# A graph network on one core: the last 48 steps of a layer pass each finish a node tile, and a step's span is 128 columns instead of 256

**Profile.** How to read it: one execution, slowest core, us unless ns; L and a number is a source line. 1 busy time by engine, 2 the same in 40 slices (tenths; PEclk the granted TensorE clock), 3 DMA queues, 4 the chain that set the end, 5 groups by cost and what they waited for, 6 DMA issues and landing times.

```text
span 8021.4 us, 121566 instructions
## 1 busy us (share of the span) xinstructions
PE 5334.4 (67%) x23909; PEld 4289.5 (53%) x23909; DVE 5348.8 (67%) x11628; ACT 1333.2 (17%) x5258; POOL 5733.3 (71%) x5860
## 2 busy tenths in 40 slices
PE   6300001777774777777777777777777777777777
PEld 5200001555553666666666666666666666666666
DVE  7800005888887777777777777777777777777777
ACT  1000001666661000010000010000100000100001
POOL 3877774777774777767777767777677777677775
PEclk7555555999997999999999999999999999999999
DMA  2000001333333333333333333333333333333333
GB/s 82 2 3 3 3 3 44 105 105 105 105 101 92 104 104 104 104 109 104 104 105 104 104 110 104 104 104 104 109 104 104 104 104 104 110 104 104 103 103 105
DMA packets 334006, 718.96 MB, mean 90 GB/s; under 512 B 118034, under 2 KB 172642, under 8 KB 333858
## 3 DMA queue, kind: packets, MB, share of 16 engines
q0 software_dynamic: 266240, 658.09, 28.7%
q1 hardware_dynamic: 67746, 60.66, 2.3%
HBM read 671.52 MB, written 46.84 MB: 90 GB/s over the span
## 4 chain that ended last, share of the span: by engine, by line
POOL 49%; issue 35%; PE 7%; DMA 3%; DVE 3%; ACT 1%; POOLq 1%; DVEq 0%; ACTq 0%; SPq 0%
POOL rows L333 41%; POOL RES L323 9%; PE psum L922 4%; PE psum L946 2%; DMA rows<-y_table,gidx_now 2%; DMA rows<-att_table,gidx_now 1%; ACT rows L417 1%; DVE onehot L638 0%; POOLq L328 0%; PE psum L855 0%; DVE ACC L651 0%; DVE X L807 0%; PE psum L844 0%; DMA RES<-score_table,RES 0%; DVE ybuf L501 0%
## 5 line engine op out<-in xcount | busy, mean ns | idle before, releaser
L333 POOL DMA_INDIRECT rows<-y_table,gidx_now x4160 | 3980.2, 957 | 1338.4 <-issue 1326.2
L922 PE MATMUL psum<-onehot,rows 128*128 128x256 f32 x16640 | 3853.3, 385 | 1263.5 <-DVE onehot L638 574.3
L922 PEld LDWEIGHTS psum<-onehot,rows 128*128 128x128 f32 x16640 | 3089.1, 191 | 1987.5 <-DVE onehot L638 1172.4
L651 DVE TENSOR_TENSOR ACC<-ACC,psum 128x512 f32 x4160 | 2852.5, 686 | 1137.0 <-PE psum L922 1120.1
L638 DVE TENSOR_SCALAR onehot<-iota_free,loc 128x256 f32<-128x256 f32 x4994 | 1813.6, 363 | 378.2 <-issue 362.6
L323 POOL DMA_INDIRECT RES<-score_table,RES x832 | 898.3, 1080 | 376.1 <-issue 374.0
L396 ACT ACTIVATE gidx_now<-gidx 128x4 int32 x1248 | 252.9, 203 | 4731.9 <-PE psum L922 4721.2
L333 POOL DMA_INDIRECT rows<-att_table,gidx_now x832 | 794.6, 955 | 326.7 <-issue 206.6
L904 PE MATMUL psum<-rows,onehot 128*128 128x260 f32 x3328 | 791.5, 390 | 250.0 <-DVE ACC L655 149.0
L904 PEld LDWEIGHTS psum<-rows,onehot 128*128 128x128 f32 x3328 | 599.5, 190 | 441.7 <-DVE onehot L638 363.0
L417 ACT ACTIVATE rows<-rows,RES 128x64 f32<-128x64 f32 x2496 | 618.4, 334 | 369.3 <-DMA rows<-att_table,gidx_now 369.3
(11 more groups left out here) (158 smaller groups left out, 1859.0 us busy)
## 6 DMA issues: line engine op xcount, KB each, us to landing
rows<-y_table,gidx_now POOLq DMA_INDIRECT x4160
y_table<-ybuf SPq DMA_DIRECT2D x140, 128.0 KB, 1.7
y_table<-rows SPq DMA_DIRECT2D x105, 128.0 KB, 1.7
RES<-score_table,RES POOLq DMA_INDIRECT x832, 2.3
rows<-att_table,gidx_now POOLq DMA_INDIRECT x832
out<-X SPq DMA_DIRECT2D x6, 896.0 KB
att_table<-ybuf SPq DMA_DIRECT2D x28, 128.0 KB
X<-in_x SPq DMA_DIRECT2D x1, 3456.0 KB
```

Source lines behind the costliest of these rows:

```text
L333: pool.indirect_dma_start(rows[:, h * GROUP + u, 0:width], None, table, bass.IndirectOffsetOnAxis(ap=gidx_now[:, h, u:u + 1], axis=0)).the ...
L651: return nc.vector.tensor_tensor(t, t, agg[:, b, :].rearrange("p (c w m) -> p c w m", c=2, w=2), ALU.add)
L922: last = nc.tensor.matmul(agg[:, s, c * W:(c + 1) * W], rows[:, h * GROUP + s, c * P:(c + 1) * P], onehot[:, s, :], start=True, stop=True)
```

**Starting point.**

| | before |
|---|---|
| median of 3 runs | 8046.94 us |
| span of the profiled execution | 8021.4 us |
| busy PE / PEld (weight load) / DVE / ACT / POOL | 67% / 53% / 67% / 17% / 71% |
| DMA | 718.96 MB, mean 90 GB/s |
| chain that ended last, by engine | POOL 49%, issue 35%, PE 7%, DMA 3%, DVE 3% |

**Reference program.**

```python
src = jnp.concatenate([_s, _d, _loop]); dst = jnp.concatenate([_d, _s, _loop])
_o = jnp.argsort(dst, stable=True)                 # edges sorted by dst
...
h = jnp.maximum(_layernorm(x, axis=-1), 0.0)
x = x + _L0_gnn_ref(h, L0_gnn_W, L0_gnn_a, edge_index_t)   # attention
h = jnp.maximum(_layernorm(x, axis=-1), 0.0)
x = x + _L1_gnn_ref(h, edge_index, L1_gnn_W0, L1_gnn_W1)
...
# _L1_gnn_ref, float32
norm = (dinv[row] * dinv[col])[:, None]            # dinv = 1/sqrt(degree)
for k in range(5):
    agg = jax.ops.segment_sum(x[row] * norm, col, num_segments=n)
    x = x @ W0[k].T + agg @ W1[k].T
```

**Patch.** The edges of a node n all lie before edge E - N + n + 1, as every later node has at least its loop. So when step 783 + n of a pass is added, tile n is complete. The last 48 steps (unrolled) each also finish one tile, and the last tile follows: TensorE multiplies the tile's sums straight from `ACC` by `wB`, VectorE updates X, ScalarE writes the `y` tile and clears the tile of `ACC`, SyncE stores to the other of two tables. In the last pass VectorE adds the residual when it takes over the dense product. A step's span now begins at the step's first node (`nfirst`), not at that node's tile, so the one-hot and the sum are 128 nodes wide; `near` holds the positions in that window, made in the set-up beside `loc`. The passes are unrolled in the program text. Attention steps stay as they were; tables are staged in 7 slots instead of 14.

```diff
+MAIN = (E - N) // P // BODY + 1          # 49 bodies
+TAIL = STEPS - MAIN * BODY               # 48 steps
+SLOTS = U
+DONE = 4
...
-    y_table = dram("y_table", (NT * P, D))
+    y_table = [dram(f"y_table{b}", (NT * P, D)) for b in range(2)]
...
-    acc_feats = ACC[:, 0:(NT + 1) * D].rearrange("p (c n m) -> p c n m", c=2, m=P)
+    acc_feats = ACC[:, 0:2 * SPAN].rearrange("p (c m) -> p c m", c=2)
...
+    fin_bank = [tps[:, 0, 0:D], tps[:, 1, 0:D], dps[:, 0, 0:D], dps[:, 1, 0:D]]
...
# GpSimd
-            with pool.Fori(1, LAYERS) as k:
-                gather_layer(k)
-
-                for i in range(NB):
-                    pool.wait_ge(g_copy, (k - 1) * NT + (i + 1) * U)
-                    pool.nop(nofuse=True)
-                    pool.memset(acc_feats[:, :, i * U:(i + 1) * U, :], 0.0).then_inc(acc_clear, 1)
-            gather_layer(LAYERS)
+            for k in range(1, LAYERS + 1):
+                table_sent(pool, k + 1)
+                gather(k, y_table[(k - 1) % 2], D)
...
# ScalarE
+                def finish(n):
+                    act.wait_ge(fin_x, (k - 1) * NT + n + 1 + DONE)
+                    act.wait_ge(slot_sent[n % SLOTS], 16 * (USES * (k + 1) + n // SLOTS))
+                    act.activation(y_slot(n), X[:, n, :], ACT.Copy, scale=dinv[:, n:n + 1]).then_inc(y_ready, 1)
+                    act.memzero(acc_feats[:, :, n * P:(n + 1) * P]).then_inc(fin_clear, 1)
...
-                        act.activation(sums_now[u], acc_feats[:, :, bass.ds(n, 1), :], ACT.Copy).then_inc(g_copy, 1)
...
# VectorE
+            def make_near(slot, col):
+                nc.vector.tensor_scalar(onehot[:, slot, 0:P], iota_free[:, 0:P], near[:, col], None, ALU.is_equal).then_inc(onehot_ready, 1)
...
             def add_layer(n, b):
-                t = acc_feats[:, :, bass.ds(n, 2), :]
-                return nc.vector.tensor_tensor(t, t, agg[:, b, :].rearrange("p (c w m) -> p c w m", c=2, w=2), ALU.add)
+                t = acc_feats[:, :, bass.ds(n, P)]
+                return nc.vector.tensor_tensor(t, t, agg[:, b, 0:D].rearrange("p (c m) -> p c m", c=2), ALU.add)
...
+                def finish(n):
+                    dve.wait_ge(fin_ps, (k - 1) * NT + n + 1 + DONE)
+                    done = nc.vector.scalar_tensor_tensor(X[:, n, :], fin_bank[n % DONE], dinv[:, n:n + 1], X[:, n, :], ALU.mult, ALU.add)
+                    done.then_inc(out_ready if final else fin_x, 1)
...
+                for i in range(MAIN, BODIES):
+                    for s, n in enumerate(step_firsts(i)):
+                        step(Q_LAYER - 1 + k, i, s, n, add_layer, make_near)
+                        if (i - MAIN) * BODY + s > 0:
+                            finish((i - MAIN) * BODY + s - 1)
+                for n in range(TAIL - 1, NT):
+                    finish(n)
...
# TensorE
+                        for c in range(2):
+                            last = nc.tensor.matmul(agg[:, s, c * P:(c + 1) * P], rows[:, h * GROUP + s, c * P:(c + 1) * P], onehot[:, s, 0:P],
+                                                    start=True, stop=True)
+                        last.then_inc(step_summed, 1)
+                        if isinstance(i, int):
+                            finish((i - MAIN) * BODY + h * GROUP + s)
+
+                def finish(n):
+                    pe.wait_ge(step_added, (Q_LAYER - 1 + k) * STEPS + min((E - N) // P + 2 + n, STEPS) + CREDIT)
+                    if not final:
+                        pe.wait_ge(fin_x, (k - 1) * NT + n + 1)
+                    elif n >= DONE:
+                        pe.wait_ge(out_ready, n + 1 - DONE)
+                    for c in range(2):
+                        last = nc.tensor.matmul(fin_bank[n % DONE], acc_feats[:, c, n * P:(n + 1) * P], wB[:, c, :], start=(c == 0), stop=(c == 1))
+                    last.then_inc(fin_ps, 1)
```

More of the change, by code:

```diff
@@ L215, in step_tiles, with step_firsts, y_slot, table_sent @@
         return tiles
-    def y_slot(u):
-        return ybuf[:, u, :] if u < U else rows[:, BODY // 2 + u - U, :]
+    def step_firsts(body):
+        _, firsts = nc.values_load_multi_w_load_instructions(
+            nfirst[0:1, bass.ds(body * BODY, BODY)], engines=(mybir.EngineType.DVE,), min_val=0, max_val=NT * P,
+            skip_runtime_bounds_check_because="a step's first node, held to the padding's start when the windows are made")
+        return firsts
+    def y_slot(n):
+        return ybuf[:, n % SLOTS, 0:D]
+    def table_sent(engine, tables):
+        for u in range(SLOTS):
+            engine.wait_ge(slot_sent[u], 16 * USES * tables)
     def all_tiles(engine, body, peel):
@@ L293, in _, with send_first @@
[L293 to L302, removed]
+            def send_first(i, count):
+                for u in range(count):
+                    n = i * PAIR + u
+                    sp.wait_ge(y_ready, n + 1)
+                    sp.dma_start(y_table[0][bass.ds(n * P, P), :], y_slot(u)).then_inc(slot_sent[u % SLOTS], 16)
@@ new lines, in _ @@
+            all_tiles(sp, send_first, False)
+            for k in range(1, LAYERS):
+                for n in range(NT):
+                    sp.wait_ge(y_ready, k * NT + n + 1)
+                    sp.dma_start(y_table[k % 2][n * P:(n + 1) * P, :], y_slot(n)).then_inc(slot_sent[n % SLOTS], 16)
+                sp.wait_ge(fin_ps, k * NT + DONE)
+                sp.dma_start(wA[:, :, 0:D], w0t[k:k + 1].rearrange("l (c p) f -> p (l c) f", p=P)).then_inc(w_layer, 16)
+                sp.dma_start(wB[:], w1t[k:k + 1].rearrange("l (c p) f -> p (l c) f", p=P)).then_inc(w_layer, 16)
@@ L307, in _ @@
[L307 removed]
+                    sp.dma_start(out[t0 * P:N, :], X[0:LAST, t0, :]).then_inc(out_sent, 16)
+            sp.wait_ge(out_sent, 16 * (len(OUT_AT) - 1))
         @block.gpsimd
@@ L441, in _, with layer, body @@
             act.wait_ge(x0_ready, NT)
[L442 to L447, removed]
+            def layer(k, final):
+                act.wait_ge(fin_x, (k - 1) * NT + DONE)
+                def body(i):
+                    m = i + (k - 1) * NT
                     for h in range(RING):
                         next_index(Q_LAYER - 1 + k, i, h)
-                        m = k * NT - NT + i
-                        if dense and h == 0:
+                        if h == 0:
                             act.activation(tileS[:, 0, :], X[:, bass.ds(i, 1), :], ACT.Copy).then_inc(z_copy, 1)
-                        if dense and h == 1:
+                        if h == 1:
                             act.wait_ge(z_tr, m + 1)
                             act.activation(tileT[:, 0, :, :], tps[:, 0, 0:D].rearrange("p (c m) -> p c m", c=2), ACT.Copy).then_inc(z_copyT, 1)
-                        if dense and h == 2:
+                        if h == 2 and not final:
                             act.wait_ge(z_ps, m + 1)
@@ L459, in body @@
                             act.activation(X[:, bass.ds(i, 1), :], dps[:, 0, 0:D], ACT.Copy).then_inc(z_done, 1)
[L461 to L472, removed]
-                        act.activation(sums_now[u], acc_feats[:, :, bass.ds(n, 1), :], ACT.Copy).then_inc(g_copy, 1)
+                def finish(n):
[3 more added lines that the diff above has]
+                    act.memzero(acc_feats[:, :, n * P:(n + 1) * P]).then_inc(fin_clear, 1)
+                with act.Fori(0, MAIN) as i:
+                    body(i)
+                for i in range(MAIN, BODIES):
+                    for h in range(RING):
+                        next_index(Q_LAYER - 1 + k, i, h)
+                        if not final:
+                            for s in range(GROUP):
+                                n = (i - MAIN) * BODY + h * GROUP + s - 1
+                                if n >= 0:
+                                    finish(n)
+                if not final:
+                    for n in range(TAIL - 1, NT):
+                        finish(n)
+            for k in range(1, LAYERS + 1):
+                layer(k, k == LAYERS)
         @block.vector
@@ L577, in _ @@
             all_tiles(dve, score_tiles, False)
+            dve.wait_ge(stepsT, 2)
+            for b in range(2):
+                w = (min(SC, 4 * b + 4) - 4 * b) * P
+                nc.vector.tensor_copy(near[:, b * 512:b * 512 + w], agg[:, b, 0:w])
+                last = nc.vector.scalar_tensor_tensor(nfirst[:, b * 512:b * 512 + w], ntile[:, b * 512:b * 512 + w], float(P),
+                                                      agg[0:1, 2 + b, 0:w], ALU.mult, ALU.add)
+            last.then_inc(near_ready, 1)
+            dve.wait_ge(near_ready, 1)
+            nc.vector.tensor_copy(near[:, STEPS:SPAD], near[:, 0:SPAD - STEPS])
             nc.vector.tensor_copy(loc[:, STEPS:SPAD], loc[:, 0:SPAD - STEPS])
@@ L602, in save @@
                     n = i * PAIR + u
-                    if u % U == 0 and (not isinstance(i, int) or i > 0):
-                        dve.wait_ge(att_sent[u // U], i * SENT)
+                    if u >= SLOTS or not isinstance(i, int) or i > 0:
```

(111 more changed lines are left out.)

80 lines of the change are left out of this document (30 added, 50 removed).

**Estimate beforehand.** The prediction took GpSimd's gathers to bound the layer passes, with the holes between passes on the path. From 8047 us it took 128 for four holes and 34 at the end, added 5 for set-up: 7890 us, 8 times in 10 within 7845 to 7935.

**Outcome.** New time over old: 0.970, so faster.

The changed kernel takes 7809.13 us (7794.94 to 7809.97, 4 runs) against 8046.59 us for the kernel before (4 runs). The ratio is 0.970, with a 95% interval of 0.9687 to 0.9714: 237 us faster, where 7890 us had been forecast within 7845 to 7935. The profiled executions span 7793.1 and 8021.4 us, 228.3 us apart. The trace of the kernel before lies 24 us under the fastest of its timed runs, and that of the changed kernel is the fastest of its four (7794.94 us), so what follows accounts for the 228 us of the two traces, not for the last 9 us of the medians.

What follows compares the result with a forecast made beforehand.

Steps and rivals of the forecast that it cites:

- That GpSimd bounds the passes, and that the hole between passes is what can be had: Layer passes: GpSimd sets the pace at 1.25 to 1.28 us a step; four holes of 57 us lie on the path.
- The hole's remainder: Between passes: landing, summing, backlog and last tile leave about 25 us of each 57 us hole; four save 128 us.
- the backlog: End of a pass: 48 tail steps slower than the gathers' 1.25 us leave 5 to 14 us.
- A tail step: Last 48 steps of a pass: sums plus 0.88 us for the tile, 1.35 us back to back, more like 1.5.
- the stretch at the end: After the last gather: 61 us shrink to about 27 us, landing, backlog, last tile and final store; saves 34 us.
- I give the 784 main steps of a pass nothing: Main steps: 128-column spans make TensorE and VectorE idle longer, not GpSimd, whose gathers take 957 ns; no gain.
- Set-up: Before the passes: turning the new windows costs about 5 us.
- The way to the other side, TensorE's clock at half: Tail: TensorE's clock halves and stays there, holes grow to some 90 us, time about 8200 us; slower given 0.04.
- The forecast of 2.7 us per tail step: Tail at half clock: a step takes about 0.93 + 1.8 = 2.7 us, so 48 lag by 70 us.

Runs made afterwards that it cites:

- the repetition: The changed kernel run again with nothing changed, as reference for the other runs: 7795.65 us, 0.971 of the time of the kernel before.

**Why the prediction was right in kind and too small.**

The main cause of the measured 237 us: a pass is 832 steps with a gather each, and its 49 tiles, once finished in a loop between passes while GpSimd stood still, are finished under the gathers of the last 48 steps. The holes in the gathering fell from 56 to 17 us each, four times (155.6 us together), and the stretch behind the last gather from 60.8 to 16.9 us (43.9 us). With the narrow spans and two tables kept, but all tiles finished after the last step, the holes were 54 us again and the kernel spanned 7972 us instead of 7794. The rest is 38 us of faster gathers, less 9 us of set-up.

- **That GpSimd bounds the passes, and that the hole between passes is what can be had:** right. Gathers follow each other about every 1.25 us in both kernels, and in the kernel before, with longer one-hots that held up no gather, VectorE was busier and the kernel faster (0.9935 of its time).
- **The hole's remainder, forecast as 25 us:** mis-sized; it measured 17.4 us in the mean. The term at fault is the backlog, the time by which TensorE lags behind the gathers when a pass ends. A tail step was put at 1.35 us, "more like 1.5", which made 5 to 14 us over 48 steps, and the 25 us took the upper end. The step is 1.31 us, sums and tile back to back with their weight loads hidden, and lags 3 us by its rate. One to three slow steps at the start of a tail added about 2 more. Read from the last step's sums, which began 9.2 to 11.0 us after the last gather where 5.8 would be no lag, the backlog was 3.4 to 5.2 us. The remainder was 4 x 8 = 30 us too dear between passes, and the stretch at the end, put at 27 us by the same backlog, was 16.9 us.
- **"I give the 784 main steps of a pass nothing":** this step failed. It took the gather's 957 ns as GpSimd's own cost. Its median was 946 ns, and the difference, 11 ns x 4160 = 46 us, was lost to VectorE. With nothing changed in the kernel before but the one-hot's input moved from SBUF to PSUM, the mean fell to 946 ns, the slowest gather from 1082 to 964 ns, and the kernel ran in 0.9935 of its time, although each one-hot took 479 ns instead of 363. The change got 38 of these 46 us as a by-product of its narrow spans. Of the 684 gathers that took 0.965 us or more in the kernel before, 676 began 0.09 to 0.20 us after a one-hot. That position occurred 693 times there, at a loss of 65 ns in the mean; in the changed kernel 469 times at 13 ns, as its one-hots are shorter. With 256-column one-hots beside 128-column sums it was 287 times at 64 ns (mean of all gathers 951 ns), with everything 256 columns wide 743 times at 68 ns (958 ns), and with the kernel before reading from PSUM 697 times at nothing. So the one-hot's width set the price and the pace of the other work how often it was paid; what shifts the one-hots was not tested.
- **Set-up, 5 us forecast:** 9.4 us (12 us in the repetition). The one thing that the change adds there is the second set of windows; no run took it out. The first gather of scores already begins 7.6 us later (121.5 instead of 113.9 us).
- **The way to the other side, TensorE's clock at half:** half true, and cheap. The granted clock did fall from 1.00 to 0.79 in the passes, as TensorE's busy share fell from 78% to 64%. In the main steps TensorE had time to spare: a pass took 1040.6 us from its first gather to its last, and 1039.0 in the kernel before with its one-hot from PSUM, where the clock was 1.00; the gathers' own time, 948 against 946 ns, is the difference. In the tail, where it had none, the clock was back at 1.00 after one to three tiles (the first two sets of finishing matmuls of the first tail took 1.91 us, the next 1.03). An estimate from the lengths of the five tails (64.6 to 63.1 us against 61.4 at full pace) puts the cost at 10 us in all. The forecast of 2.7 us per tail step would have needed the low clock to last through the tail.
- **Summed up:** forecast were 157 us of gain; 27.6 us more came from the holes, 9.9 us more from the end, 38.2 us from the gathers, and 4.4 us less from the set-up: 228.3 us, the difference of the two traces.

What the narrow span did is not seen in a table of busy shares. With spans of 256 columns and the tiles still finished in the tail, the tail step was 1.73 us against 1.25 us per gather; TensorE fell behind, GpSimd waited for row slots (35 us more than usual), the holes were 28.8 us, and the gathers 958 ns: 0.9883 of the time before instead of 0.971. The two parts of the change are worth more together than apart.

The Trainium skill (SBUF — State Buffer, Who interferes with whom) says that VectorE and GpSimd share a pair of SBUF ports, that `tensor_scalar` in its two-port modes takes the whole pair, and that a VectorE operation with at most one SBUF input outside those modes leaves GpSimd alone. It also says that the later of two such instructions waits for the whole of the earlier one. The runs here agree: the one-hot from SBUF slowed gathers by up to 0.14 us (1082 against 946 ns), while the same operation reading from PSUM, and the adds with one operand in PSUM, slowed none. That the mode is the cause is not shown directly; what is shown is that it depends on where the one-hot reads. The sizes fit such a full wait, but one that counts from 0.13 us after the gather's start. A one-hot of 0.35 us beginning 0.11 us ahead of a gather had 0.24 us left and cost it 0.12 us (1.06 against 0.94), and of the 693 such places more than nine in ten agree with that 0.13 us to 5 ns. In the other direction, a one-hot from SBUF that began 0.45 to 0.55 us after a gather took 0.57 us instead of 0.35, while from PSUM it took 0.48 wherever it began.

Left open: why only one-hots that began at least 0.09 us before a gather held it up, what part of a gather needs the ports, and whether the remaining 0.30 us between two gathers can be shortened. Neither was tried.

**What to carry to other kernels.**

Work between two passes of a loop is best moved under the engine that bounds the loop. Whether it fits is a matter of the rate of one step in the tail against the bounding engine's rate, and halving the other work of that step can decide it. Before an engine's mean is taken as its own cost, compare it with its minimum and median: a mean above the median can be time lost to another engine, here 46 us, and one operand moved from SBUF to PSUM got it back. Whether two engines get in each other's way depends on where one starts within the other, so a small edit elsewhere can change how often it happens; count the positions before a cause is dismissed.

**What the runs showed of the hardware that was not expected.**

- An indirect gather on GpSimd of 128 rows of 1 KB took 942 to 964 ns when VectorE's only frequent SBUF-to-SBUF operation was gone. When such an operation had begun 0.09 to 0.20 us before it, the gather took up to 1082 ns: it lost what was left of the operation 0.13 us after its own start.
- The loss goes both ways. The same one-hot of 0.35 us took 0.57 us in the median when it began 0.45 to 0.55 us after a gather; with its input in PSUM it took 0.48 us everywhere (at most 0.49).
- The one-hot of 128x256 float32 took 0.35 us from SBUF and 0.48 us from PSUM; from SBUF, 128 columns took 0.28 us. The slower form was the better one for the kernel.
- TensorE's granted clock was 1.00 at a busy share of 78% and 0.79 at 64%. In the main steps nothing waited for it; at the start of the tails the lower level cost an estimated 10 us in all.
- A tile's four finishing matmuls and a step's four sums ran back to back every 1.31 us with their eight weight loads, at full clock.
